# Workspace stage of a two-layer decoder: logits by slot row, values behind the first logits, another order of the norms

### What is the reference?

```python
def _rms(x, w):
    return x * jax.lax.rsqrt(jnp.mean(x * x, axis=-1, keepdims=True) + EPS) * w
for _ in range(NB):                                   # NB = 2
    logits = _rms(x, norm_pre_w) @ compete_w.T + compete_b
    slot_logits = jnp.swapaxes(logits, 1, 2)
    vals, idx = jax.lax.top_k(slot_logits, k_eff)     # 4 of 512
    wgt = jax.nn.softmax(vals, axis=-1)
    wx = x @ write_w.T + write_b
    gathered = jnp.take_along_axis(wx[:, None], idx[..., None], axis=2)
    written = jnp.einsum('bsk,bskd->bsd', wgt, gathered)
    ws = _rms(ws + written, norm_post_w)
    q = (x @ wq.T + bq).reshape(Bq, Lq, H, hd)
    kk = (ws @ wk.T + bk).reshape(Bq, S, H, hd)
    vv = (ws @ wv.T + bv).reshape(Bq, S, H, hd)
    att = jax.nn.softmax(jnp.einsum('blhd,bshd->bhls', q, kk) * scale, axis=-1)
    ctx = jnp.einsum('bhls,bshd->blhd', att, vv).reshape(Bq, Lq, Dd)
    x_b = ctx @ out_proj_w.T + out_proj_b
    x = _rms(x + x_b, norm_post_w)
...
x = _layernorm(x + _L1_ffn_ref(...), axis=-1)
```

### Which lines change?

Phase E is gone: the compete logits of all batches are made in S, already by slot row (L), and so is a tile R of the same shape with each token's root factor, by matmuls of a broadcast column with the identity; VectorE multiplies the two and adds the bias. What is left of E, the mean and its root, is phase Q. The value part of S becomes phase V, behind A of the first batch. The mean and root of N become phase R, ahead of the next batch's B. In round two VectorE adds the residual in place of GpSimd, and the last affine is phase O. The order of `seq` is new. VectorE prepares the compete weights in Q instead of at its start.

```diff
@@
-        seq = [("X", 0, 0), ("X", 0, 1), ("E", 0, 0), ("X", 0, 2), ("E", 0, 1), ("X", 0, 3), ("E", 0, 2), ("E", 0, 3)]
+        seq = [("X", 0, 0), ("X", 0, 1), ("Q", 0, 0), ("X", 0, 2), ("Q", 0, 1), ("X", 0, 3), ("Q", 0, 2), ("Q", 0, 3)]
         for r in range(R):
-            seq += [("S", r, None), ("A", r, 0), ("A", r, 1)]
-            for b in range(B):
-                seq += [("B", r, b), ("C", r, b)]
-                if b + 2 < B:
-                    seq.append(("A", r, b + 2))
-                seq.append(("N", r, b))
-                if r == 0:
-                    seq.append(("X", 1, b))
-                    if b > 0:
-                        seq.append(("E", 1, b - 1))
-            if r == 0:
-                seq.append(("E", 1, B - 1))
-
-        slot_uses = [("L", 2), ("G", 3), ("gx", 4), ("gxT", 5), ("w", 6), ("wsT", 7), ("k", 0), ("v", 1)] \
-            + [(("m", k), 4 + k) for k in range(KD)] + [("lb", 2)] + [(("u", b), (0, 1, 3, 2)[b]) for b in range(B)]
+            def then(b, r=r):
+                return [("X", 1, b)] if r == 0 else [("O", r, b)]
+
+            def mean(b, r=r):
+                return [("Q", 1, b)] if r == 0 else []
+
+            seq += [("S", r, None), ("A", r, 0), ("V", r, None), ("A", r, 1)]
+            seq += [("B", r, 0), ("C", r, 0), ("A", r, 2), ("R", r, 0), ("B", r, 1), ("C", r, 1), ("N", r, 0)]
+            seq += [*then(0), ("A", r, 3), ("R", r, 1), *mean(0), ("B", r, 2), ("C", r, 2), ("N", r, 1)]
+            seq += [*then(1), ("R", r, 2), *mean(1), ("B", r, 3), ("C", r, 3), ("N", r, 2)]
+            seq += [*then(2), ("R", r, 3), *mean(2), ("N", r, 3), *then(3), *mean(3)]
+
+        slot_uses = [("L", 2), ("R", 3), ("G", 3), ("gx", 4), ("gxT", 5), ("w", 6), ("wsT", 7), ("k", 0)] \
+            + [(("m", k), 4 + k) for k in range(KD)] + [("lb", 2)]
+        value_uses = [("v", 1)] + [(("u", b), b % 2) for b in range(B)]
@@ gpsimd
-                elif ph == "N":
+                elif ph == "R":
                     rstd(rs_y, ms_y, y_ms, y_rs, r * B + b, cols)
-                    if r == R - 1:
-                        for t in range(T):
-                            i = b * T + t
-                            pool.wait_ge(*xw_ready.after(r * B + b, t + 1))
-                            pool.tensor_tensor(c.x[:, i, :], c.x[:, i, :], xw[:, i, :], ALU.add).then_inc(resid.sem, 1)
-                        rstd(rstd_f, veps_f, var_ready, rstd_ready, b, cols)
+                elif ph == "O":
+                    rstd(rstd_f, veps_f, var_ready, rstd_ready, b, cols)
@@ scalar
-                    act.wait_ge(*ps.full(0, ("L", r)))
-                    if r == 0:
-                        act.wait_ge(small, 16 * 16)
-                        act.wait_ge(zeroed, 1)
-                    act.activation(lrow[:, 0:S], ps.ap(("L", r)), ACT.Identity, bias=cb[:, 0:1]).then_inc(ps.freed(("L", r)), 1)
+                    act.wait_ge(*ps.full(0, ("R", r)))
+                    act.activation(rrow[:, :], ps.ap(("R", r)), ACT.Copy).then_inc(ps.freed(("R", r)), 1)
@@ vector
-                elif ph == "E":
+                elif ph == "Q":
                     mean(ms, ssq, cols, x_sq, x_ms, turn)
-                    dve.wait_ge(*ps.full(0, ("c", r, b)))
-                    dve.wait_ge(*x_rs.after(turn, 1))
-                    if r > 0 and b == 0:
-                        dve.wait_ge(*ps.full(0, ("L", r - 1)))
-                    dve.tensor_tensor(ltok[:, :, b * SB:(b + 1) * SB],
-                                      ps.ap(("c", r, b))[:, 0:T * SB].rearrange("p (t s) -> p t s", t=T),
-                                      rs[:, cols].unsqueeze(2).broadcast_to([P, T, SB]), ALU.mult) \
-                       .then_inc(ps.freed(("c", r, b)), 1)
+                    if r == 0 and b == 0:
+                        dve.wait_ge(small, 16 * 16)
...
                 elif ph == "S":
-                    dve.wait_ge(*ps.released(0, ("L", r)))
+                    dve.wait_ge(*ps.full(0, ("L", r)))
+                    dve.wait_ge(*ps.released(0, ("R", r)))
+                    dve.wait_ge(zeroed, 1)
+                    dve.drain()
+                    dve.tensor_tensor(lrow[:, 0:S], ps.ap(("L", r)), rrow[:, :], ALU.mult).then_inc(ps.freed(("L", r)), 1)
+                    dve.drain()
+                    dve.tensor_scalar(lrow[:, 0:S], lrow[:, 0:S], cb[:, 0:1], None, ALU.add)
+                    dve.drain()
                     dve.max(top[:, :], lrow[:, :])
@@ vector
+                elif ph == "R":
+                    mean(ms_y, ssq_y, cols, y_sq, y_ms, turn)
                 elif ph == "N":
-                    mean(ms_y, ssq_y, cols, y_sq, y_ms, turn)
                     dve.wait_ge(*y_rs.after(turn, 1))
...
                     if r == R - 1:
-                        for t in range(T):
-                            i = b * T + t
-                            dve.wait_ge(*resid.after(b, t + 1))
+                        dve.drain()
+                        for i in tiles:
+                            dve.tensor_tensor(c.x[:, i, :], c.x[:, i, :], xw[:, i, :], ALU.add)
+                        dve.drain()
+                        for i in tiles:
                             dve.bn_stats(stats_f[:, i, :], c.x[:, i, :])
@@ tensor
-                elif ph == "E":
-                    if r == 0 and b == 0:
+                elif ph == "S":
+                    if r == 0:
                         pe.wait_ge(cw_ready, 1)
+                    ps.wait_empty(pe, 0, ("L", r))
                     for k in range(KD):
-                        pe.wait_ge(*ps.released(0, ("x", r, b, k)))
-                    ps.wait_empty(pe, 0, ("c", r, b))
+                        for bb in range(B):
+                            pe.wait_ge(*ps.released(0, ("x", r, bb, k)))
+                            mm = pe.matmul(ps.ap(("L", r))[bb * SB:(bb + 1) * SB, :], cw[:, k, :], xT[bb][:, k, :],
+                                           start=(k == 0), stop=(k == KD - 1))
+                    mm.then_inc(ps.filled(("L", r)), 1)
+                    ps.wait_empty(pe, 0, ("R", r))
                     for t in range(T):
-                        for k in range(KD):
-                            mm = pe.matmul(ps.ap(("c", r, b))[:, t * SB:(t + 1) * SB], xT[b][:, k, t * P:(t + 1) * P],
-                                           cw[:, k, :], start=(k == 0), stop=(k == KD - 1))
-                    mm.then_inc(ps.filled(("c", r, b)), 1)
-                elif ph == "S":
-                    for bb in range(B):
-                        pe.wait_ge(*ps.released(0, ("c", r, bb)))
-                    transposes(("L", r), lambda t: ltok[:, t, :])
+                        for bb in range(B):
+                            pe.wait_ge(*x_rs.after(r * B + bb, 1))
+                            mm = pe.matmul(ps.ap(("R", r))[bb * SB:(bb + 1) * SB, t * P:(t + 1) * P],
+                                           rs[:, bb * T + t:bb * T + t + 1].broadcast_to([P, SB]), c.ident[:, :],
+                                           start=True, stop=True)
+                    mm.then_inc(ps.filled(("R", r)), 1)
...
+                elif ph == "V":
+                    slots_by("v", wv, r)
                     pe.wait_ge(*ps.released(0, ("v", r)))
```

More of the change, by code:

```diff
@@ L2019, in workspace_rounds @@
         rs_y = sb("row_rstd_y", [P, B * T])
-        ltok = sb("slot_logits_by_token", [P, T, BS])
+        rrow = sb("rstd_by_slot_row", [P, S])
         lrow = sb("slot_logits", [P, S + 8])
@@ L2065, in workspace_rounds @@
         att_exps, att_ready = cnt("token_exps_ready"), cnt("att_ready")
-        resid, var_ready, rstd_ready, nmr_ready = (cnt(x) for x in (
-            "residual_added", "final_var_ready", "final_rstd_ready", "final_shift_ready"))
-        resid.per = T
+        var_ready, rstd_ready, nmr_ready = (cnt(x) for x in (
+            "final_var_ready", "final_rstd_ready", "final_shift_ready"))
         normed = cnt("final_normed", T)
         stored = c.sem("out_stored")
-        seq = [("X", 0, 0), ("X", 0, 1), ("E", 0, 0), ("X", 0, 2), ("E", 0, 1), ("X", 0, 3), ("E", 0, 2), ("E", 0, 3)]
+        seq = [("X", 0, 0), ("X", 0, 1), ("Q", 0, 0), ("X", 0, 2), ("Q", 0, 1), ("X", 0, 3), ("Q", 0, 2), ("Q", 0, 3)]
@@ L2093, in workspace_rounds @@
                 uses += [(("x", r, b, k), k % 2, 1) for k in range(KD)]
-            elif ph == "E":
-                uses.append((("c", r, b), 2, 1))
             elif ph == "S":
                 uses += [((key, r), bank, 1) for key, bank in slot_uses]
+            elif ph == "V":
+                uses += [((key, r), bank, 1) for key, bank in value_uses]
             elif ph == "A":
@@ L2150, in _ @@
                 cols = None if b is None else slice(b * T, (b + 1) * T)
-                if ph == "E":
+                if ph == "Q":
                     rstd(rs, ms, x_ms, x_rs, r * B + b, cols)
@@ L2228, in _ @@
                     squared(xw, ssq_y, b * T, lambda t: ps.released(0, ("y", r, b, t)), y_sq)
```

(85 more changed lines are left out.)

### What does the profiler show before the change?

The page is one execution under the profiler, slowest core; times in us unless marked ns, Lnnn a source line. Parts: engine busy times, 40 slices in busy tenths (PEclk is TensorE's granted clock), DMA queues, the critical chain, the costliest instruction groups (busy, mean ns, idle before and its releaser), DMA issues. The chain is left out here.

```text
span 2837.7 us, 34319 instructions
## 1 busy us (share of the span) xinstructions
PE 2289.5 (81%) x11736; PEld 1585.3 (56%) x11760; DVE 1510.5 (53%) x2222; ACT 1153.4 (41%) x2123; POOL 946.5 (33%) x569
## 2 busy tenths in 40 slices
PE   3888888857873866776799999999999999687762
PEld 3454535336763544453677777777777777464430
DVE  1656665534544567474455665566556655524244
ACT  2636353523322332231555545555555555322222
POOL 2424342410004022020455545555555555310113
PEclk9999999978996988898999999999999999858676
DMA  2000000010001000000211111111111111120001
GB/s 99 1 1 1 1 1 1 1 56 1 1 22 60 16 1 16 1 1 14 93 45 63 62 52 45 44 67 44 44 44 44 45 44 48 39 74 1 1 15 44
DMA packets 63214, 88.86 MB, mean 31 GB/s; under 512 B 6224, under 2 KB 41424, under 8 KB 62096
## 3 DMA queue, kind: packets, MB, share of 16 engines
q1 hardware_dynamic: 63120, 87.60, 9.3%
HBM read 75.00 MB, written 4.19 MB: 28 GB/s over the span
## 5 line engine op out<-in xcount | busy, mean ns | idle before, releaser
L1826 DVE RECIPROCAL s_inv_sums<-banks 128x512 f32<-128x512 f32 x64 | 214.8, 3356 | 343.3 <-PE banks L1939 340.0
L1700 POOL TENSOR_TENSOR s_qk_rstd<-s_mean_sq,minus_half 128x8 f32<-128x8 f32 x64 | 118.5, 1852 | 500.6 <-DVE s_mean_sq L1813 500.6
L573 DVE TENSOR_REDUCE s_neg_max<-banks 128x1 f32<-128x512 f32 x256 | 169.8, 687 | 119.7 <-PE banks L634 119.5
L1932 PE MATMUL banks<-s_probsT,s_v 128*128 128x512 f32 x512 | 231.1, 594 | 0.0
L1763 ACT ACTIVATE s_probsT<-banks,s_minus_bound,s_qk_rstd 128x512 f32<-128x512 f32 x256 | 177.0, 782 | 92.5 <-PE banks L200 88.5
L530 ACT ACTIVATE s_probsT<-banks 128x512 f32<-128x512 f32 x256 | 145.2, 599 | 108.4 <-PE banks L648 107.5
L198 PE MATMUL banks<-s_w_proj_hi,xT_hi 128*128 (+1 forms) x512 | 170.3, 333 | 2.9 <-DVE s_ctxT_lo L1874 2.9
L1932 PEld LDWEIGHTS banks<-s_probsT,s_v 128*128 128x128 f32 x512 | 97.5, 190 | 111.1 <-issue 108.5
L634 PE MATMUL banks<-s_kT,s_qT 96*128 96x512 f32 x256 | 123.9, 489 | 40.4 <-DVE s_neg_max L573 24.6
L1693 POOL TENSOR_TENSOR s_w_proj_lo<-s_w_proj_raw,s_w_proj_hi 128x2048 f32 (+1 forms) x33 | 152.1, 4608 | 13.0 <-ACT s_w_proj_hi L1726 13.0
L1734 ACT ACTIVATE s_squares<-banks 128x512 f32<-128x512 f32 x64 | 38.2, 597 | 288.6 <-PE banks L200 288.6
(11 more groups left out here) (381 smaller groups left out, 6181.1 us busy)
## 6 DMA issues: line engine op xcount, KB each, us to landing
s_w_proj_raw<-l1x_wq SPq DMA_DIRECT2D x33, 512.0 KB, 4.6
s_w_out_raw<-l1x_wo SPq DMA_DIRECT2D x33, 512.0 KB, 3.8
s_w_proj_raw<-l1x_wk SPq DMA_DIRECT2D x33, 256.0 KB, 4.9
s_w_proj_raw<-l1x_wv SPq DMA_DIRECT2D x33, 256.0 KB, 5.0
x_cur<-x_all SPq DMA_DIRECT2D x8, 1024.0 KB, 7.2
x_all<-x SPq DMA_DIRECT2D x4, 1024.0 KB, 9.4
s_ctxT<-ctxT SPq DMA_DIRECT2D x8, 512.0 KB, 5.5
out<-x_all SPq DMA_DIRECT2D x4, 1024.0 KB, 4.3
```

Of the source, the lines that this page charges most:

```text
L573: dve.tensor_reduce(nmax[:, h % 2, t, 0:1], ps.ap(s), AX.X, ALU.max, negate=True) \
L1700: pool.tensor_tensor(rs[:, j, :, :], ms[:, j, :, :], c.mhalf[:, 0:T * HP].rearrange("p (t h) -> p t h", h=HP), ALU.pow) \
L1826: dve.reciprocal(inv[:, h, :], pb.ap(("sum", h))).then_inc(pb.freed(("sum", h)), 1)
L1932: mm = pe.matmul(pb.ap(("o", h)), v[:, k, h * DX:(h + 1) * DX], probsT[:, h, k, :], start=(k == 0), stop=(k == T - 1))
```

### What were the times without the change?

| | |
|---|---|
| time, median of 3 runs | 2839.25 us (2838.71 to 2841.98) |
| the profiled execution: its time, its span | 2839.78 us, 2837.7 us |
| PE busy over the span | 2289.5 us, 81% |
| DVE busy | 1510.5 us, 53% |
| ACT busy | 1153.4 us, 41% |
| POOL busy | 946.5 us, 33% |

### What was expected?

The prediction took the stage as bound by TensorE's small matmuls and a chain of small ScalarE, VectorE and GpSimd steps, not transfers. Terms -25, 0, -36 and -22 gave -83: 2839 to 2756 us, 8 in 10 between 2732 and 2782.

### Did it help?

The edit saved 2.3% of the run time.

The changed kernel takes 2773.45 us (median of 4, 2771.16 to 2777.99); the kernel before took 2838.98 us beside it (2834.74 to 2841.98). The ratio is 0.9771, 95% interval 0.9759 to 0.9783: 65.5 us or 2.3% faster. The profiled execution took 2771.16 us, its span is 2769.4 us. The kernel before was timed again beside the experiments: 2836.85 us (2829.05 to 2840.51, seven runs) beside the first four, and 2832.10 us (2827.92 to 2838.93, and one slow run of 3221.23 us that the ratios leave out) beside the last two. The ratios of the experiments are to these times, and medians from different occasions can differ by some us for that alone.

What follows compares the result with a forecast made beforehand.

Steps and rivals of the forecast that it cites:

- The head: Stage start to first slot maximum: 32 wider matmuls of about 5 us replace narrow ones, maximum near 2502, about -25 us.
- ScalarE then bounds this stretch: Head of round one: with the narrow matmuls gone, ScalarE's 11.78 us were to be the bound.
- The slot chains: Key path behind the slot maximum: loses value matmuls, waits for VectorE's key copy, about 0 us.
- the saved value matmuls: Slot chain: value matmuls leave the key path, and values still come before the second batch's softmax; net about 0.
- The first loop: Round-one loop: four narrow groups leave TensorE, mean and root run ahead of the norm; near 64 us instead of 100, -36.
- 15 us a batch: Round-one loop: latency of some 15 us a batch, beside bounds of VectorE's 36.86 us and ScalarE's 31.23.
- The last loop: Round-two loop: residual adds go to VectorE, overlap stays partial; about 84 us instead of 106, -22.
- adds of 6.27 us on GpSimd: Round-two loop: these residual adds, per batch on the chain, become VectorE adds of about 2.8 us.
- VectorE gain 11 us of work: Round-two loop: VectorE was to take on 11 us on top of its 50.94.
- the final affine on ScalarE: Round-two loop: it still stands ahead of the next batch's copies, so overlap stays partial; no size of its own.
- The way in which it could have been slower: TensorE granted 0.50 throughout: some 75 us more, a VectorE-bound last loop 11 more, 2842 us; chance of slower 0.02.

### Why was the prediction right, and which of its terms were not?

The forecast was 2756 us, 83 us less, with a range of 2732 to 2782; measured were 2773.45 us, 65.5 us less. Direction and range held, the sum was too large. The stage itself became 60.2 us shorter, 22.8 us less than forecast; the other 5.3 us of the 65.5 lie outside it, where nothing was changed, so the time came out nearer to the forecast than the terms did. The stage has five parts: the head, up to the first slot maximum, and in each of two rounds the slot chain, up to the first matmul with the folded values, and a loop over four batches. The clock is TensorE's granted clock as a share of full speed.

**The main cause.** The change is faster mainly because the slot logits no longer go through 16 narrow matmuls a batch and round (x as the 128-column weight, 32 moving columns). Eight groups of 3.7 to 7.0 us, 45.3 us in all, stood on the chain before; the wide form takes 5.6 us of TensorE for all four batches in round one and 4.7 us in round two. With the narrow form alone put back, the stage grew from 303.1 to 340.5 us and the kernel took 2813.75 us instead of 2773.45. The second cause, not much smaller, is the order of the phases. With the old order alone put back, the stage was 332.7 us and the kernel took 2807.31 us. As each engine keeps the order of the list, ScalarE then copies a batch's attention weights only behind the root, norm, transposes and squares of the batch before: in the first loop the second batch's matmuls with the folded values started 24.8 us behind the first's, in the new order 13.0 us. The two causes don't add up in the first loop: put back alone they cost 20.1 and 13.4 us, 8.3 more than the 25.2 us that it lost. About that much can be the clock. Its four narrow groups took 18.3 us before, three of them at 0.94 to 0.97, and 27.0 us when the narrow form was put back, at 0.50 to 0.59. Seen from the other side, with the old order in both, the loop took 100.4 us with narrow logits and 88.6 us with wide ones. A third, of 6.8 us, is that VectorE no longer waits for small weights before its first copies of x: with this early wait alone put back the stage was 309.9 us.

**The head: forecast -25, measured -27.3 us.** The size held, in part by luck, as the account did not. The prediction put all of it down to the narrow matmuls, which are worth 15.7 us by the run that put them back alone. The early wait is worth 5.6 to 6.7 us (46.8 against 41.2 with narrow logits, 32.2 against 25.5 with wide ones), and the prediction did not speak of it, although it is plain in the kernel before: the first copy of x by VectorE came 9.9 us into the stage, behind its wait for a load of slots. 6.0 us more are the granted clock. With both the wait and the narrow form put back, TensorE had the same matmuls in the head as before, in the same order; it was granted 0.90 and 0.95 in the second and third narrow group, where it had been 0.50, and the head took 46.8 us instead of 52.8. That ScalarE then bounds this stretch was right: it is busy 15.27 of 25.5 us, and its chain of copies and squares runs through to the last batch, so that the wait, put back, shows in full.

**The slot chains: forecast 0, measured +4.7 us in each round.** This step failed. The prediction saw that VectorE's key copy would now be waited for and took the saved value matmuls as the balance. But they aren't saved. They come between the first and the second batch's logits, and the second batch's softmax, which stands ahead of the first batch's transposed weights on ScalarE, ends last. In their old place they had filled TensorE's waits for VectorE; in the new place TensorE waits 0.95 us on the key copy, 1.69 us on the folded keys and 1.32 us on the value copy, 3.96 of the 4.7 us. With the values back in their old place the chains took 50.6 and 52.4 us, as before, and the kernel 2764.83 us, 8.6 us less than the changed one.

**The first loop: forecast -36, measured -25.2 us.** Both sources of the gain were right, fewer groups on TensorE and another order, but the latency was taken too short. The prediction took 15 us a batch and a short tail. The folded-value matmuls of the four batches start at 2547.3, 2560.3, 2581.3 and 2595.6, so the way from the second to the third alone is 21.0 us. On it lie the first batch's norm (2.66 us) and transposes (3.23 us), then the fourth batch's logits (4.86 us) and the front of its softmax, all in series, as the third batch's copy waits behind them on ScalarE. Behind 2595.6 another 26.9 us go to the last batch's matmuls, the norm, transposes and squares of the third batch, then the norm and transposes of the last, and the logits.

**The last loop: forecast -22, measured -17.1 us.** This step failed in its reason. That adds of 6.27 us on GpSimd become some 2.8 us on VectorE (measured 2.5) is worth nothing: with the adds back on GpSimd the loop took 89.5 us against 89.7. From the first norm to the last statistic of a batch it is 7.7 us with GpSimd, whose adds overlap with VectorE's work, and 7.8 us with VectorE, which does norm, add and statistics one after the other with drains between. Nor did VectorE gain 11 us of work, as forecast: it was busy 52.09 us, and 51.04 before, as its norms of a tile took 745 ns where they took 1247 beside GpSimd's adds. What shortened the loop is the order: with the old one it took 105.6 us, with the residual on VectorE all the same, where it had been 106.8 before. TensorE's waits for the attention weights of the second and the third batch were 18.14 us each before and are 2.26 and 1.84 us now. That the final affine on ScalarE still stands ahead of the next batch's copy was right; it shows as 13.55 us in which TensorE waits for the fourth batch's weights, 15.67 us before.

**The clock.** The way in which it could have been slower was that TensorE, with less work, would be granted 0.50 throughout. The opposite came: 0.74 in the head (0.53 before), 0.80 in the first loop (0.68 before), 0.88 and 0.85 in the slot chains (0.85 and 0.83 before), 0.68 in the last (0.66 before). Why it is granted more, no run tells.

**What stays open.** Of the 65.5 us, 60.2 are the stage's in the profiled executions. The rest lies ahead of the stage, where the instructions are the same; the stage began at 2474.4 us before and between 2466.3 and 2472.5 us in the seven other kernels. The medians of the unchanged kernel on three occasions were 2838.98, 2836.85 and 2832.10 us. No run here tells whether that is more than a difference between executions.

### What carries over to other kernels?

Where one operand is only 32 columns wide, make it the weight, let the long one move, and put four such products side by side: the logits of four batches then cost TensorE 4.7 us, where 3.75 us went to one at a like clock (0.95). Independent work that fills an engine's waits is not free to move; before it is put elsewhere, ask what that engine would then wait for. And before an add is moved from a slow engine to a fast one, measure from the first to the last step of the group: 6.27 us that overlap were no worse than 2.5 us that don't. An order of phases that every engine has to keep is worth a trial of its own: here it was worth nearly as much as the matmuls.

### What did the runs show of the hardware?

Narrow matmuls cost little less than wide ones with the same weight. The 16 matmuls of a batch, with a 128-column weight and 32 moving columns, stand as 32 records in the trace; they took 6.67 us at the clock of 0.50, 208 ns a record. 16 transposes with 128 moving columns, a record each, took 3.66 us beside them, 229 ns a record. A quarter of the moving columns saved a tenth. These are the transposes and the narrow group behind them, from the chain of the kernel before:

```profile
2496.64 3.66 PE banks L2380 x16
2500.30 6.67 PE banks L2391 x32
```

That their weight loads are the reason is likely, but not shown: in the last group of round two they are busy for 6.87 of 6.97 us. They overlap with one another, as 64 of them with a mean of 332 ns fill 13.8 us. This is one group of them in the kernel before, at 0.50 in both rounds, from the groups by form:

```profile
L2391 PEld LDWEIGHTS banks<-s_compete,s_xT_last 128*128 128x128 f32 x64 | 13.8, 332 | 1.1 <-issue 1.1
```

The changed kernel has loads of 128 and of 32 columns close together in its slot chains, in round one both at 1.00:

```profile
L2435 PEld LDWEIGHTS banks<-s_kkT_by_head,s_wq 128*128 128x128 f32 x64 | 7.3, 192 | 2.3 <-DVE s_kkT_by_head L2244 2.3
L2450 PEld LDWEIGHTS banks<-s_wo,s_vvT_by_head 128*32 128x32 f32 x64 | 1.6, 108 | 7.3 <-DVE s_folded_v L2311 3.1 <-DVE s_vvT_by_head L2244 3.0 <-issue 1.2
```

The Trainium skill, "TensorE: Matmul & The Clock Gate", section "LDWEIGHTS (loading the stationary operand)", states that the load's time goes with the columns of the weight. The trace agrees in direction, 192 ns for 128 columns and 108 ns for 32, but the time falls less than the columns. The Trainium skill, "TensorEngine Tiling (Array Packing)", section "When to Use Tiling", gives for a moving operand of 32 columns the swap of the operands with four column tiles. That is what the change does, and the trace agrees: at a clock of 0.95 the logits of four batches took 3.77 + 0.97 us in round two of the changed kernel, and those of one batch 3.75 us before.

The same matmuls in the same order were granted 0.50 in the kernel before and a mean of 0.59 in the kernel with narrow logits and early wait put back, in one execution of each, with TensorE busy 40.3 of 42.1 us and 34.3 of 36.1 us. One group of 32 took 6.67 us at the lower level and 3.77 us at the higher one, and the clock fell back in mid-stretch, as the 7.02 us of the last group show. A head of 53 us held 6 us that TensorE's instructions don't account for.

VectorE was slower beside GpSimd. A norm of a 128x512 tile took 1247 ns on VectorE, on average, while GpSimd added the tiles before it, and 745 ns in the kernel that differs only in having these adds on VectorE. GpSimd's adds took 1593 ns each, VectorE's 687 ns.
